# Moving two of eight partial sums of VectorE to other steps of a recurrent loop

**Profile.** How to read it: one execution, slowest core, us unless ns; L and a number is a source line. 1 busy time by engine, 2 the same in 40 slices (tenths; PEclk the granted TensorE clock), 3 DMA queues, 4 the chain that set the end, 5 groups by cost and what they waited for, 6 DMA issues and landing times. The chain is left out here.

```text
span 2896.4 us, 92475 instructions
## 1 busy us (share of the span) xinstructions
PE 2458.2 (85%) x37125; PEld 1765.6 (61%) x37130; DVE 1678.1 (58%) x7106; ACT 1101.8 (38%) x4210; POOL 753.1 (26%) x1226
## 2 busy tenths in 40 slices
PE   5998888884599888968999999999757878999998
PEld 3556666664355566645676766766524556777774
DVE  2543555555455454436777777776354855666674
ACT  1332333333133222324565555655354432333332
POOL 1210000000121000016677777767242310000000
PEclk9997555555599878989999999999758965999899
DMA  2000000000000000015455454545100000000000
GB/s 91 3 2 2 2 2 2 2 2 35 7 2 2 1 0 1 0 69 111 106 113 109 111 111 102 119 102 122 35 34 1 2 2 2 2 2 2 2 2 16
DMA packets 110106, 103.97 MB, mean 36 GB/s; under 512 B 90496, under 2 KB 90496, under 8 KB 108800
## 3 DMA queue, kind: packets, MB, share of 16 engines
q1 hardware_dynamic: 109696, 98.24, 13.6%
HBM read 89.81 MB, written 8.39 MB: 34 GB/s over the span
## 5 line engine op out<-in xcount | busy, mean ns | idle before, releaser
L671 POOL TENSOR_TENSOR l2r_beta_s<-l2r_state,l2r_beta_f 128x256 f32<-128x256 f32 x512 | 370.2, 744 | 191.3 <-ACT l2r_state L574 189.5
L827 DVE TENSOR_TENSOR l2r_pre<-l2r_o_ps,l2r_beta_s 128x256 f32<-128x256 f32 x512 | 197.9, 421 | 83.6 <-PE l2r_o_ps L454 74.8
L574 ACT ACTIVATE l2r_state<-l2r_pre 128x256 f32<-128x256 f32 x512 | 190.0, 417 | 50.7 <-DVE l2r_pre L827 50.0
L140 PE MATMUL l0r_bank<-main_x,l0r_wx_half 128*128 128x32 f32 (+2 forms) x480 | 150.1, 413 | 60.5 <-ACT l0r_out_gate L196 59.9
L140 PEld LDWEIGHTS l0r_bank<-main_x,l0r_wx_half 128*128 128x128 f32 x480 | 118.9, 312 | 81.6 <-ACT l0r_out_gate L196 79.5
L1824 PEld LDWEIGHTS l3r_bank<-main_x,l3r_wx_half 128*128 128x128 f32 x480 | 97.7, 230 | 93.7 <-issue 49.9
L442 PE MATMUL l2r_d_ps<-l2r_state,l2r_kq 128*32 128x128 f32 x2056 | 147.5, 279 | 0.9 <-ACT l2r_state L574 0.7
L194 ACT ACTIVATE l0r_gates<-l0r_bank 128x24 f32<-128x24 f32 x256 | 48.6, 190 | 237.0 <-PE l0r_bank L152 237.0
L1963 ACT ACTIVATE l3r_gates<-l3r_bank 128x24 f32<-128x24 f32 x256 | 48.6, 190 | 230.8 <-PE l3r_bank L1836 230.8
L1807 POOL TENSOR_SCALAR main_y<-l3r_h_ring 128x128 f32<-128x128 f32 x16 | 8.4, 528 | 479.9 <-DVE l3r_h_ring L2117 479.9
L228 DVE SCALAR_TENSOR_TENSOR l0r_both<-l0r_gates 128x16 f32<-128x16 f32 x256 | 44.6, 174 | 152.4 <-ACT l0r_gates L194 152.4
(11 more groups left out here) (585 smaller groups left out, 7149.9 us busy)
## 6 DMA issues: line engine op xcount, KB each, us to landing
l2r_beta_f<-l2r_beta_store SPq DMA_DIRECT2D x256, 256.0 KB, 3.3
main_odd_layers<-in_l SPq DMA_DIRECT2D x1, 4826.5 KB, 14.5
main_odd_layers<-in_l SPq DMA_DIRECT2D x1, 3672.0 KB, 16.3
l2r_v_store<-l2r_v_part SPq DMA_DIRECT2D x32, 96.0 KB, 5.6
l2r_v_rows<-l2r_v_store SPq DMA_DIRECT2D x16, 192.0 KB, 4.5
main_decay<-in_decay SPq DMA_DIRECT2D x1, 3072.0 KB, 9.9
main_even_layers<-in_l SPq DMA_DIRECT2D x1, 2762.5 KB, 9.6
l2r_beta_store<-l2r_beta_tok SPq DMA_DIRECT2D x128, 16.0 KB, 1.6
```

Of the source, the lines that this page charges most:

```text
L140: nc.tensor.matmul(into, wx_half[:, g * P:(g + 1) * P], x_b[:, :, w * LW + lo:w * LW + hi].rearrange("p b t -> p t b"), start=False, stop= ...
L574: nc.scalar.activation(state[:, h * 2 * P:(h + 1) * 2 * P], pre[:, h * 2 * P:(h + 1) * 2 * P], ACT.Tanh).then_inc(state_ready[h], 1)
L671: nc.gpsimd.tensor_tensor(beta_s[:, half].rearrange("p (g r) -> p g r", g=HG), state[:, half].rearrange("p (g r) -> p g r", g=HG), beta_f[ ...
L827: nc.vector.tensor_tensor(pre[:, half].rearrange("p (c n) -> p c n", c=2), o_ps[:, 2 * h:2 * h + 2, 0:P], beta_s[:, half].rearrange("p (c ...
```

**Timings so far.**

| what | value |
|---|---|
| time, median of 3 runs | 2887.84 us (2885.82 to 2889.96) |
| profiled execution, its own time | 2898.19 us |
| profiled execution, span | 2896.4 us |
| VectorE busy | 1678.1 us (58%) |
| TensorE (PE) busy | 2458.2 us (85%) |
| L827 VectorE, both halves of the state's sum | 512 instructions, 197.9 us busy, 83.6 us idle before |
| first and last `sq` piece (L872) | 1374.3 us and 2067.0 us |
| granted TensorE clock, 1419 to 1465 us and 1700 to 1746 us | 1.00 |

**Computes.**

```python
def step(S, inp):                      # delta-rule attention, 256 steps
    k, v, q, beta = inp
    kn = k / (jnp.linalg.norm(k, axis=-1, keepdims=True) + 1e-06)
    retrieved = jnp.einsum('bhij,bhj->bhi', S, kn)
    delta = v - retrieved
    S = jnp.tanh(beta[..., None] * S + delta[..., None] * kn[..., None, :])
    Sq = jnp.einsum('bhij,bhj->bhi', S, q)
    out = Sq * jax.nn.silu(Sq)
    return (S, out)
...
y = jnp.einsum('btm,dm->btd', cell_out, W_out)
```

**Change tried.** The same 8 pieces are summed, in the same order and size, still by VectorE and still before the end of step 9. Pieces 4 and 6 (counted from 0) are issued one step later (step 5 in place of 4, step 8 in place of 7); piece 5 stays in step 6 and piece 7 in step 9. Of the steps in which `project` has work on VectorE too, 1, 4 and 7 held a piece before, and 1 and 5 do after.

```diff
-SQ_STEPS = (0, 1, 2, 3, 4, 6, 7, 9)
+SQ_STEPS = (0, 1, 2, 3, 5, 6, 8, 9)
```

**Forecast.** A chain of 256 steps, each set by VectorE's late h or the state's own loop, was taken as the bound; 0.50 - 0.44 + 0.38 us in 13 bodies plus 0.4 us won about 6.1 us: 2881.8 us, between 2879.0 and 2885.5.

**Outcome.** New time over old: 0.9968, so close to no change.

The kernel after took 2882.47 us, the median of 19 runs (2875.29 to 2887.85), against 2889.96 us for 19 runs of the kernel before beside it (2878.30 to 2901.25). The ratio is 0.9968 with a 95% interval of 0.9956 to 0.9980: faster by 0.32%, about 9 us, with 6 to 13 us inside the interval (the two medians lie 7.5 us apart, the two means 9.3 us). This is the forecast direction and a time inside the forecast range.

The account below looks back on a forecast made before the run.

Parts of the forecast that it names:

- The path through h: In VectorE's order h stands behind the pieces, and TensorE takes its products before the delta products: a late h delays the next sum.
- Step 4 without its piece: In step 4, removing the piece starts h, and so the next sum, 0.50 us earlier.
- Step 5 with a piece: In step 5, a piece begins about 1436.15 and ends the step at 1437.93 instead of 1437.49: 0.44 us lost.
- Step 7 without its piece: In step 7, the time falls from 3.06 us to about 2.68 us: 0.38 us won.
- the floor: The shortest step the state's own loop allows, taken as 2.68 us from step 5, which held only beta's 0.41 us.
- Step 8: In step 8, a piece is nearly free: next sum due near 1446.1 by h, but TensorE allows none before about 1446.2.
- The bodies and the sum: 13 bodies with LSTM and output win 0.44 us each, one later body with projections 0.4 us: about 6.1 us, 0.21%.
- counter-case: GpSimd's root chain or TensorE's extra work sets steps 7 and 8; 13 bodies lose about 0.1 us each: 2889.2 us.

**Why the prediction was right, and where it was off.**

**The main cause.** VectorE works through each of the loop's 256 time steps in a fixed order: the row of delta and read-out (L819), the state's sum (L827), then other waves' work such as a piece of the partial sums (L872), then the LSTM's h (L794). A step is the time from one such sum to the next; a body is 16 steps, counted from 0, and 13 of the bodies hold both pieces and an LSTM. The loop became 6.76 us shorter because one piece of about 0.6 us left a step in which VectorE's work delayed the LSTM's h (step 7, 3.10 to 2.73 us) for one that waits for TensorE anyway (step 8, 2.87 us before and after). Moving that piece alone took 5.03 us off the loop and 0.16% off the kernel; moving the other piece alone, from step 4 to step 5, took 1.58 us off the loop and nothing measurable off the kernel.

**The path through h, held.** The prediction said that a piece delays the next sum through the h behind it. In steps 1, 4 and 7 of the kernel before and 1, 4 and 5 of the kernel after, the sum followed h's start by 1.27 us in the mean and the row by 1.20 us; in the steps where the row waits for TensorE (5 and 8 before, 7 and 8 after) it followed the row by 0.92 to 0.94 us. TensorE's timeline in step 7 of the kernel before shows the wait:

```profile
1442.36 0.48 PE L388 MATMUL l2r_lstm_psb<-l2r_h_ring,l2r_w_part 128*128 128x56 bf16 x12 [0.36 <-DVE l2r_h_ring L794]
1442.76 0.50 PE L454 MATMUL l2r_o_ps<-l2r_rows,l2r_outer 32*128 32x128 f32 x8
```

It stood idle for 0.36 us until h, which had started at 1442.06, then ran the h products (L388) and behind them the delta products (L454), and the next sum started at 1443.34. Issuing h ahead of the piece, with the piece left in step 4, took that step from 3.48 to 3.19 us although the row stayed 2.28 to 2.29 us behind the sum. In program order too TensorE's h products stand ahead of the delta products. The Trainium skill ("TensorE: Matmul & The Clock Gate", section "Part 3: Packing small matmuls — row/col tiling") says that matmuls start and end in program order without reordering; by that rule a late h must hold the delta products behind it, and the trace agrees: they start 0.40 us behind the h products.

**Step 4 without its piece, held.** The saving was forecast at 0.50 us, from the piece's start to h's start, and measured 0.51. A piece's recorded duration there is 0.58 us, but h starts 0.50 us after it. The Trainium skill ("Perfetto Trace Analysis", section "DVE / Act Engine Instruction (TENSOR_ADD, Activation, etc)") says that the recorded window runs until the write is acknowledged, while the next instruction may begin its prefetch once the engine has finished executing. The overlap of 0.08 us in the trace agrees, and a forecast by durations would have been too large by that much.

**Step 5 with a piece, held.** A loss of 0.44 us was forecast, by setting the piece behind beta's 0.41 us (L850) and adding 1.78 us from a piece's start to the next sum. The mean over the bodies is 0.41.

**Step 7 without its piece, held but for one body.** The forecast was 0.38 us, down to the floor that step 5 had shown. The mean is 0.37: 0.36 in the twelve later bodies, and 0.50 in the first one that has pieces. In that body of the kernel before VectorE's timeline reads:

```profile
1393.37 0.76 DVE L827 TENSOR_TENSOR l2r_pre<-l2r_o_ps,l2r_beta_s 128x256 f32<-128x256 f32 x2 [0.15 <-PE l2r_o_ps L454]
...
1394.74 0.51 DVE L856 TENSOR_SCALAR l2r_norm<-l2r_norm 128x8 f32<-128x8 f32 x1 [0.26 <-issue]
...
1395.41 0.54 DVE L872 TENSOR_REDUCE l2r_sq<-l2r_rows 128x64 f32<-128x256 f32 x1
...
1397.07 0.76 DVE L827 TENSOR_TENSOR l2r_pre<-l2r_o_ps,l2r_beta_s 128x256 f32<-128x256 f32 x2 [0.29 <-PE l2r_o_ps L454]
```

VectorE stood idle for 0.26 us ahead of the add (L856), which then took 0.51 us there and not 0.16, so step 7 lasted 3.70 us and h came too late for the floor to matter even without the piece; all 0.50 us of the piece counted. The add is late and slow in the same way in this body of all five profiled kernels (0.26 us idle, then 0.51 to 0.52 us), so it is no scatter; its cause stays open.

**Step 8, held.** It was called nearly free, since the row waited 0.42 us for TensorE. h came 0.11 us later in the mean (1.40 to 1.51 us behind the sum) and the sum not at all.

**The bodies and the sum, slightly too small.** 13 bodies at 0.44 us and 0.4 us for the one with projections but no LSTM gave 6.1 us. The last term held: that body went from 43.82 to 43.38 us. The loop gained 6.76 us, because a steady body gained 0.47 (46.48 to 46.01 us) and not 0.44, and because the first body with pieces gained 0.71 (46.26 to 45.55 us). The predicted time of 2881.8 us lies 0.7 us under the measured median. That close a match is partly luck: the forecast gain of 6.1 us is smaller than the 7.5 us between the two medians, and it was taken off 2887.84 us, a start 2.1 us under the median of the later 19 runs, so the two errors partly cancel; the runs of one kernel spread over 12 to 23 us. Two times in the prediction are also 0.1 us too high by their own terms: 2887.84 less 6.1 is 2881.7, and with 13 bodies losing 0.1 us each the counter-case gives 2889.1, not 2889.2.

**The other side did not happen.** The prediction's strongest counter-case was that GpSimd's small root operations or TensorE would set step 7 once VectorE did not. Step 7 went down to 2.68 us with TensorE as the last wait, and GpSimd ended no wait in the rows shown of it. In the whole kernel after, the add of step 7 (L856) waited for GpSimd once, 0.2 us, in the body without an LSTM.

**What stays open.** The measured ratio stands for about 9 us and the loop accounts for 6.8. The interval, 6 to 13 us, holds the loop's share, and the code outside the loop is the same but for the order of the last eight pieces, which take 4.1 us in both kernels, so nothing asks for a second cause; but these runs cannot exclude one of 2 us. The profiled runs cannot decide it either, as the stretches outside the loop alone differed by up to 12 us among five kernels that are the same there.

**What to carry to other kernels.**

When small filler work is spread over the steps of a pipelined recurrence, cost each place by what stands right behind it in the engine's order and by what that in turn releases, not by the engine's busy time: here the same 0.6 us cost 0.37 to 0.51 us in three places and nothing in a fourth. Look for the step whose last wait is for another engine and put the filler there; swapping one busy step for another is a trade. For a change of a fraction of a per cent, measure the stretch that it touches in the trace, since here the stretch came out within 0.2 us of what was reckoned for each of the two single moves, and within 0.7 us for both together, while the whole kernel's runs scattered by about twelve or more.

**What the runs showed that was not expected.**

The loop is far more regular than the kernel around it. Ahead of the loop the same code took between 1318.08 and 1327.99 us over five profiled kernels, at a granted clock of 0.74 to 0.75; in the loop, at 1.00, the steps that a change leaves alone repeated within 0.02 us in the mean. The order of h and the piece matters in both directions: with h first, steps that held only a piece grew by about 0.1 us, as the row then came 1.98 us after the sum and not 1.77, and the loop in total gained 1.62 us.

Step 0 already held a piece at such a place. TensorE has the bias and the last recurrence's inputs there too (1409.82 and 1410.03 us in the kernel after), the row waits 0.59 us for TensorE (at 1421.86 us in the kernel before), and the sum follows h only after 1.64 us in the mean, not after 1.27. By the same reading this piece costs nothing; moving it was not tried.
